# Recommendation tower: ids spread by matmul, another order of gram rounds, and gram matmuls of two samples

## The diff under test

The ids of every table but the first are spread by one matmul of a chosen column of the identity with the transposed ids, into one of two PSUM banks, and ACT copies them from there twice (as they are and shifted). The DRAM scratch and its copies are gone. The first table's comparisons run in two halves. The tables' weights (`w_pairs`) are loaded three rows at a time from the fourth table on, and the mask is built on DVE instead of GpSimd. Tile 1's first gram round stands ahead of tile 0's layer 1, and the later work is in a written-out order. A gram matmul takes two samples, and a round is spread over two banks, with two rounds in flight where there were four.

```diff
-BETWEEN = [(0, 1, 1, 1), (0, 1, 1, 1), (0, 1, 1, 1), (1, 0, 0, 0)]
+LATER = [("rows", 1, 2), ("rows", 1, 3), ("rows", 2, 0), ("rows", 2, 1), ("rows", 2, 2), ("out", 0), ("rows", 2, 3),
+         ("out", 1), ("rows", 3, 0), ("rows", 3, 1), ("rows", 3, 2), ("out", 2), ("rows", 3, 3), ("out", 3)]
...
-            bank = ps_gram[:, (2, 3, 0, 1)[r % 4], 0:GROUPS_PER_ROUND * (F - 1)]
-            return bank.rearrange("p (m g) -> p m g", g=F - 1)
+            banks = ps_gram[:, 2 * (r % 2):2 * (r % 2) + 2, 0:GROUPS_PER_ROUND * (F - 1)]
+            return banks.rearrange("p b (m g) -> p b m g", g=2 * (F - 1))
...
-            sp.wait_ge(s_idsT, 1)
-            sp.dma_start(ids_dram, ids_T[:, :]).then_inc(s_ids_dram, 16)
-            sp.wait_ge(s_ids_dram, 16)
-            spread_ids(SPREAD_ON_PE)
-            first_pairs = 5
             for i in range(RAWS, LOOKS):
                 sp.wait_ge(s_lo, split(i - RAWS))
                 load_table(i)
-                sp.wait_ge(s_oh, compared(i - IDS_BUFS))
-                spread_ids(i)
-                if i >= first_pairs:
-                    n = 5
-                    f0 = n * (i - first_pairs)
-                    for f in range(f0, f0 + n if i + 1 < LOOKS else F - 1):
-                        load_pairs(sp, f, w_pairs, A["W_top1"], s_w1)
+                n = 3
+                f0 = n * (i - RAWS)
+                for f in range(f0, f0 + n if i + 1 < LOOKS else F - 1):
+                    load_pairs(sp, f, w_pairs, A["W_top1"], s_w1)
...
             def ids_out(i):
                 act.wait_ge(s_bc, i + 1)
-                last = copy(ids_all[:, i, 0, :], ps_l[i][:, :])
+                if i >= IDS_BUFS:
+                    act.wait_ge(s_oh, compared(i - IDS_BUFS))
+                b, spread = i % IDS_BUFS, ps_l[i % 2][:, :]
+                last = copy(ids_all[:, b, 0, :], spread)
                 if i:
-                    act.wait_ge(s_consts, 1)
-                    last = act.activation(ids_all[:, i, 1, :], ps_l[i][:, :], ACT.Identity, bias=minus_one[:, :])
+                    last = act.activation(ids_all[:, b, 1, :], spread, ACT.Identity, bias=minus_one[:, :])
                 last.then_inc(s_shift, 1)
-            def shift_ids(i):
-                if i >= IDS_BUFS:
-                    act.wait_ge(s_oh, compared(i - IDS_BUFS))
-                act.wait_ge(s_spread[i - SPREAD_ON_PE], 16)
-                act.activation(ids_all[:, i % IDS_BUFS, 1, :], ids_all[:, i % IDS_BUFS, 0, :], ACT.Identity,
-                               bias=minus_one[:, :]).then_inc(s_shift, 1)
...
+            def spread_ids(i):
+                if i == 1:
+                    pe.wait_ge(s_chosen, 1)
+                    pe.wait_ge(s_idsT, 1)
+                else:
+                    pe.wait_ge(s_shift, i - 1)
+                pe.matmul(ps_l[i % 2][:, :], chosen[:, ONE_HOT[i]:ONE_HOT[i] + 1].to_broadcast([TABLES, P]),
+                          ids_T[:, :], start=True, stop=True).then_inc(s_bc, 1)
...
-                elif r > 3:
-                    pe.wait_ge(s_pk_act, r - 3)
-                    pe.wait_ge(s_pk_dve, r - 3)
+                else:
+                    pe.wait_ge(s_pk_act, r - 1)
+                    pe.wait_ge(s_pk_dve, r - 1)
                 products = gram_psum(r)
                 for m in range(GROUPS_PER_ROUND):
-                    for j in range(SPG):
-                        sample = feat[:, t, (h * GROUPS_PER_ROUND + m) * SPG + j, :]
-                        last = pe.matmul(products[Q * j:Q * j + Q, m, :], sample, sample[:, 0:F - 1],
+                    for j in range(0, SPG, 2):
+                        at = (h * GROUPS_PER_ROUND + m) * SPG + j
+                        samples = feat[:, t, at:at + 2, :]
+                        last = pe.matmul(products[Q * j:Q * j + 2 * Q, m // 8, m % 8, :],
+                                         samples.rearrange("d s f -> d (s f)"), samples[:, :, 0:F - 1],
                                          start=True, stop=True)
...
+                if i == 0:
+                    spread_ids(2)
+                if i + SPLITS < LOOKS:
+                    spread_ids(i + SPLITS)
...
+            transpose_rows(1, 2)
+            grams(0, 0)
+            transpose_rows(1, 3)
+            grams(0, 1)
+            grams(1, 0)
+            layer1(0)
+            transpose_rows(2, 0)
+            grams(1, 1)
+            layer2(0, 0)
+            layer2(0, 1)
+            transpose_rows(2, 1)
+            transpose_rows(2, 2)
+            layer1(1)
+            out_layer(0)
+            transpose_rows(2, 3)
+            grams(2, 0)
+            layer2(1, 0)
+            layer2(1, 1)
+            grams(2, 1)
+            out_layer(1)
+            transpose_rows(3, 0)
+            transpose_rows(3, 1)
+            layer1(2)
+            transpose_rows(3, 2)
+            layer2(2, 0)
+            layer2(2, 1)
+            out_layer(2)
+            transpose_rows(3, 3)
+            grams(3, 0)
+            grams(3, 1)
+            layer1(3)
```

More of the change, by code:

```diff
@@ L105, in dlrm_tower @@
         ids_f = sb("ids_f", [P, TILES * TABLES])
-        ids_T = sb("ids_T", [TABLES, BATCH])
+        ids_T = sb("ids_T", [TABLES, BATCH], fp32r)
         ident = sb("ident", [P, P])
+        chosen = sb("chosen", [TABLES, TABLES], fp32r)
         row_of = sb("row_of", [P, CH])
+        ramp = sb("ramp", [P, GB])
         is_pair = sb("is_pair", [P, GB])
@@ L157, in dlrm_tower @@
         s_bc = sem("s_bc")
-        s_ids_dram = sem("s_ids_dram")
-        s_spread = [sem(f"s_spread{i}") for i in range(SPREAD_ON_PE, LOOKS)]
+        s_chosen = sem("s_chosen")
         s_shift = sem("s_shift")
@@ L175, in dlrm_tower @@
         s_h2 = [sem(f"s_h2{m}") for m in range(2)]
[L177 to L193, removed]
+        early = [("rows", n // len(GROUPS), n % len(GROUPS)) for n in range(len(EARLY_AFTER))]
+        uses = [("look", i) for i in range(LOOKS)] + LATER
         use_of = {u: n for n, u in enumerate(uses)}
@@ L307, in _ @@
                       allow_small_or_imprecise_dtypes=True).then_inc(s_ident, 1)
[L309 to L315, removed]
+            pool.iota(ramp[:, :], pattern=[[-1, GB]], base=0, channel_multiplier=1,
+                      allow_small_or_imprecise_dtypes=True).then_inc(s_ident, 1)
             pool.wait_ge(s_ids, 16)
@@ L343, in in_order, with rows_out @@
             return op(dst.rearrange("n (m j) -> n j m", j=SPG), src.rearrange("n (j m) -> n j m", j=SPG), *args, **kw)
[L345 to L348, removed]
+        def rows_out(eng, copy, t, g):
+            if read_by(("rows", t, g)) is eng:
+                evac_rows(eng, copy, t, g)
         def evac_rows(eng, copy, t, g):
@@ L362, in pack @@
                     m = GROUPS_PER_ROUND
-                    src = gram_psum(ROUNDS * t + h)[Q * j:Q * j + Q, :, GB * k:GB * k + n]
-                    last = copy(pairs[Q * k:Q * k + Q, 0:n, t, j, m * h:m * h + m],
-                                src.rearrange("f m g -> f g m"))
+                    at = (F - 1) * (j % 2) + GB * k
+                    src = gram_psum(ROUNDS * t + h)[Q * j:Q * j + Q, :, :, at:at + n]
+                    dst = pairs[Q * k:Q * k + Q, 0:n, t, j, m * h:m * h + m]
+                    last = copy(dst.rearrange("f g (b m) -> f g b m", b=2), src.rearrange("f b m g -> f g b m"))
             last.then_inc(done, 1)
@@ L409, in _ @@
             ids_out(0)
-            split_hi_first(1, s_raw[0])
             act.wait_ge(s_set, 1)
             copy(ids_T[:, :], ps_gram[0:TABLES, 0, :]).then_inc(s_idsT, 1)
+            split_hi_first(1, s_raw[0])
+            act.wait_ge(s_consts, 1)
             ids_out(1)
             split_hi(1)
+            ids_out(2)
             split_hi(2)
-            shift_ids(2)
             for i in range(LOOKS):
@@ L420, in _ @@
                     split_hi(i + SPLITS)
-                    shift_ids(i + SPLITS)
+                    ids_out(i + SPLITS)
                 if i in EARLY_AFTER:
@@ L446, in layer2_out @@
                     .then_inc(s_h2[1], 1)
[L448 to L458, removed]
+            rows_out(act, copy, 1, 2)
+            pack(act, copy, 0, 0, (2, 3), s_pk_act)
+            rows_out(act, copy, 1, 3)
+            pack(act, copy, 0, 1, (2, 3), s_pk_act)
+            pack(act, copy, 1, 0, (2, 3), s_pk_act)
+            h1_out(0)
+            rows_out(act, copy, 2, 0)
+            pack(act, copy, 1, 1, (2, 3), s_pk_act)
+            layer2_out(0)
+            rows_out(act, copy, 2, 1)
+            rows_out(act, copy, 2, 2)
+            h1_out(1)
+            out_layer_out(act, copy, 0)
+            rows_out(act, copy, 2, 3)
+            pack(act, copy, 2, 0, (2, 3), s_pk_act)
+            layer2_out(1)
+            pack(act, copy, 2, 1, (2, 3), s_pk_act)
+            out_layer_out(act, copy, 1)
+            rows_out(act, copy, 3, 0)
+            rows_out(act, copy, 3, 1)
+            h1_out(2)
+            rows_out(act, copy, 3, 2)
+            layer2_out(2)
```

(109 more changed lines are left out.)

21 lines of the change are left out of this document (7 added, 14 removed).

## What the kernel has to compute

```python
e = jnp.stack([tbl_0[ids[:, 0]], ..., tbl_25[ids[:, 25]]], axis=1)
combined = jnp.concatenate([dense_features[:, None, :], e], axis=1)     # 512 x 27 x 128
interactions = jnp.einsum('bfd,bgd->bfg', combined, combined)
iu, ju = jnp.triu_indices(27, k=1)
z = jnp.concatenate([dense_features, interactions[:, iu, ju]], axis=1)
h = jnp.concatenate([z, dense_features], axis=1)                        # 512 x 607
h = jnp.maximum(h @ W_top1 + b_top1, 0.0)                               # 512 x 512
h = jnp.maximum(h @ W_top2 + b_top2, 0.0)                               # 512 x 256
y = h @ W_top3                                                          # 512 x 1
```

## Where the time went without the edit

| | before |
|---|---|
| median of 3 runs | 143.27 us (140.83 to 144.07) |
| the profiled execution | 142.57 us, its span 140.7 us |
| busy PE / DVE / ACT / POOL | 111.9 / 70.0 / 59.5 / 69.7 us |
| granted clock of PE, mean | 0.926 |
| DMA moved | 14.78 MB, mean 105 GB/s |
| chain that ended last: DMA `pairs<-ids_dram` | 24% of the span |
| chain that ended last: PE `ps_l` L644 (layer 1) | 23% |
| chain that ended last: PE `ps_gram` L616 (gram) | 9% |

### Its profile

How to read it: one execution, slowest core, us unless ns; L and a number is a source line. 1 busy time by engine, 2 the same in 40 slices (tenths; PEclk the granted TensorE clock), 3 DMA queues, 4 the chain that set the end, 5 groups by cost and what they waited for, 6 DMA issues and landing times.

```text
span 140.7 us, 3782 instructions
## 1 busy us (share of the span) xinstructions
PE 111.9 (80%) x1609; PEld 97.1 (69%) x1609; DVE 70.0 (50%) x150; ACT 59.5 (42%) x129; POOL 69.7 (50%) x76
## 2 busy tenths in 40 slices
PE   5994879998099859595658999879787997559991
PEld 5773667786077538464548998779676996559991
DVE  3398699892364673997353005811086003650110
ACT  3634276753326383893650116541258112571001
POOL 4788787787787777877777777600000000000000
PEclk9999999999956999999755799999999999995999
DMA  3793899999999999932122221100000000000000
GB/s 93 217 256 100 214 244 237 232 211 231 203 228 222 219 214 195 308 92 56 49 56 61 56 55 50 54 23 0 0 5 5 5 0 0 5 5 0 5 0 1
DMA packets 7461, 14.78 MB, mean 105 GB/s; under 512 B 2260, under 2 KB 2780, under 8 KB 7445
## 3 DMA queue, kind: packets, MB, share of 16 engines
q1 hardware_dynamic: 5397, 10.35, 31.9%
q0 software_dynamic: 2048, 4.20, 13.0%
HBM read 14.48 MB, written 0.06 MB: 103 GB/s over the span
## 4 chain that ended last, share of the span: by engine, by line
PE 43%; DMA 30%; ACT 9%; DVE 8%; issue 7%; SPq 1%; ACTq 0%; DVEq 0%
DMA pairs<-ids_dram 24%; PE ps_l L644 23%; PE ps_gram L616 9%; DVE one_hot L495 5%; ACT pairs L371 4%; DMA ids_dram<-ids_T 4%; PE ps_x L593 2%; PE ps_l L657 2%; DMA table<-in_tbl_dram 2%; ACT pairs L386 2%; PE ps_x L574 2%; DVE pairs L465 1%; PE ps_x L576 1%; ACT feat L371 1%; PE ps_x L668 1%
## 5 line engine op out<-in xcount | busy, mean ns | idle before, releaser
L325 POOL DMA_INDIRECT rows<-in_tbl_dram,ids_i x64 | 68.1, 1064 | 20.2 <-issue 19.2
L574 PE MATMUL ps_x<-one_hot,table_hi 125*128 125x512 f32 x80 | 33.8, 422 | 6.9 <-ACT feat L371 4.4
L576 PE MATMUL ps_x<-one_hot,table_lo 125*128 125x512 f32 x80 | 32.6, 408 | 0.0
L644 PE MATMUL ps_l<-pairs,w_pairs 128*128 128x128 f32 (+1 forms) x224 | 31.3, 297 | 0.9 <-DVE pairs L465 0.9
L644 PEld LDWEIGHTS ps_l<-pairs,w_pairs 128*128 128x128 f32 (+1 forms) x224 | 29.9, 213 | 1.1 <-issue 1.1
L495 DVE TENSOR_SCALAR one_hot<-pairs,row_of 125x1024 fp32r<-125x1024 f32 (+1 forms) x44 | 28.1, 702 | 4.6 <-ACT pairs L386 4.6
L574 PEld LDWEIGHTS ps_x<-one_hot,table_hi 125*128 125x128 f32 x80 | 15.9, 199 | 12.8 <-ACT feat L371 7.3
L465 DVE COPY pairs<-ps_gram 32x112 f32<-32x112 f32 x64 | 16.5, 258 | 13.2 <-PE ps_gram L616 12.4
L371 ACT ACTIVATE pairs<-ps_gram 32x112 f32<-32x112 f32 x64 | 16.0, 250 | 14.9 <-PE ps_gram L616 14.3
L518 DVE TENSOR_SCALAR h<-ps_l,cols 128x128 f32<-128x128 f32 x11 | 4.2, 379 | 31.4 <-PE ps_l L644 31.3
L371 ACT ACTIVATE table_hi<-table 125x1024 fp32r<-125x1024 f32 (+1 forms) x11 | 10.8, 983 | 18.2 <-DMA table<-in_tbl_dram 18.2
(11 more groups left out here) (47 smaller groups left out, 64.8 us busy)
## 6 DMA issues: line engine op xcount, KB each, us to landing
table<-in_tbl_dram SPq DMA_DIRECT2D x9, 448.0 KB
pairs<-ids_dram SPq DMA_DIRECT2D x8, 256.0 KB, 11.5
w_pairs<-in_W_top_dram SPq DMA_DIRECT2D x26, 64.0 KB
rows<-in_tbl_dram,ids_i POOLq DMA_INDIRECT x64, 7.7
w_dense<-in_W_top_dram SPq DMA_DIRECT2D x2, 256.0 KB, 15.0
w<-in_W_top_dram SPq DMA_DIRECT2D x1, 512.0 KB, 17.1
table<-in_tbl_dram SPq DMA_DIRECT2D x9, 52.0 KB
table<-in_tbl_dram SPq DMA_DIRECT2D x2, 224.0 KB
```

Of the source, the lines that this page charges most:

```text
L325: pool.indirect_dma_start(rows[:, at, t % ROW_BUFS, :], None, A[f"tbl_{GATHER[at]}"], bass.IndirectOffsetOnAxis(ap=ids[:, col:col + 1], ax ...
L574: pe.matmul(ps_x[bank_of(use)][:, :], table_hi[:, b, c * D:c * D + D], hot, start=(c == 0), stop=False)
L576: last = pe.matmul(ps_x[bank_of(use)][:, :], table_lo[:, b, c * D:c * D + D], hot, start=False, stop=(c == CH - 1))
L644: last = pe.matmul(ps_l[n % 2][:, n // 2 * P:n // 2 * P + P], w, x, start=(c == GB), stop=(c == GB - 1))
```

## Expected

The prediction took the kernel as bound by DMA around the ids. From 143.3 us it subtracted 8.5 (lookups), 4 (order of rounds) and 0.5 (two-sample grams), about 130 us; it said 129.5, range 124 to 136.

## Measured

The kernel now needs 10.1% less time.

| | before | after |
|---|---|---|
| median | 142.66 us (140.83 to 144.07, 4 runs) | 127.26 us (127.02 to 129.53, 4 runs) |
| ratio, 95% interval | | 0.899 [0.889, 0.909] |
| profiled execution, its span | 142.57 us, 140.7 us | 127.1 us, 125.3 us |
| last lookup ends (in the span) | 62.6 us | 54.6 us |
| from there to the end ("tower" below) | 78.1 us | 70.7 us |

The time fell by 15.4 us. Executions of one kernel spread by up to 8 us, with a lower granted clock in the longer ones, so a time is given as the median with the range of all. By the two spans, 8.0 us of that are gained before the last lookup ends and 7.4 us behind it.

A forecast was written before the change was run, and what follows sets the result against it.

The forecast's parts named there:

- The lookup stage: Ten table lookups: 4.6 us a table with ids spread by matmul, ending near 54 us, 8.5 us gained.
- The reason given for it: Lookup stage: bound by DMA around the ids, its chain of waits holding two id-row copies of 13.24 and 15.69 us.
- The 4 us taken for the new order of gram rounds: Behind the lookups: gram rounds placed ahead of or between layers cover part of the packing waits, 4 us gained.
- The two-sample grams: Gram rounds: half as many matmuls, twice as wide, equal to 1 us better overall; 0.5 us in the sum.
- PE's idle time as one sum: Behind the lookups: TensorE has some 62 us of work and idles 13 to 15 us.
- The gathers as a floor: GpSimd gathers until about 91 us, last rows near 97, about 25 us of work behind: floor near 122 us.
- The way to a slower kernel: Two-sample gram matmuls not running beside each other: round 3.5 us instead of 1.8, adding 14, about 146 us; slower 0.03.

## Afterwards

### Why the prediction was right, and where its sum was wrong

The forecast was 129.5 us, between 124 and 136, faster. Measured were 127.26 us against 142.66, a ratio of 0.899 [0.889, 0.909].

The main cause is in two halves. First, the id copies left the DMA engines: a kernel with the ids by matmul and the old grams and order took 133.2 us (131.0 to 133.5) against 141.5 (137.3 to 145.3) for the kernel before on the same chip, and its lookups ended at 53.5 us instead of 62.6. Second, gram matmuls of two samples took away stalls of PE inside the gram rounds and the half clock behind them: with the old order and the new ids, putting them in takes the time from 133.2 to 128.6 us (128.2 to 129.7), and the stretch behind the lookups from 77.1 to 71.8 us. The new order of rounds gives the last 1.3 us (128.6 to 127.3). These steps compare medians taken on different chips, on which the kernel before took 141.5 to 142.7 us, so each is good to about a microsecond.

- **The lookup stage was sized rightly: 8.5 us forecast, 8.0 measured.** I had taken 4.6 us a table and an end near 54 us; the trace after shows 4.66 us from one table's spread of ids to the next and an end at 54.6, with PE busy throughout. PE bounds the stage now.
- **The reason given for it was half right.** The prediction read the 13 to 16 us copies in the chain as what the lookups wait for. With eight copies of the same size left in the queue, and nobody waiting for them, the lookups still ended at 58.9 us, and the kernel took 135.3 us; with the copies in use again it was 60.3 us and 135.2 us. The stage moves 220 to 230 GB/s as it is, so 2.1 MB more delay the tables as much as the ids. Of the 5.7 us by which the real copies move the end of the stage, 4.3 us are the volume. The split holds for the profiled executions; the times of both kernels spread over 5 to 7 us, and by their shortest ones (130.4 and 133.1 us, after 127.0) the volume is nearer to half.
- **The 4 us taken for the new order of gram rounds were too many: it measures 1.3 us.** With the old order put back into the changed kernel the time was 128.6 us. The new order covers the packing ahead of layer 1 of tiles 0 and 1 only; ahead of tile 2's and tile 3's, PE still idles 1.4 and 2.3 us for it. With one-sample grams the new order even seems to cost 2.4 us, by medians whose ranges overlap.
- **The two-sample grams, put down as equal to 1 us better, were the step that failed.** They are worth 4.6 us by the medians with the old order and 8.3 us with the new one (one sample put back: 135.6 us). I compared only undisturbed rounds. By that measure they are worse: 2.05 us a round against 1.76, 2.3 us over eight rounds. What I passed over were these "issue" rows between and inside gram rounds in the chain before, and the clock of 0.50 from 70 to 75 us behind the first two:

```profile
65.77 1.83 issue
67.60 0.55 PE ps_x L593 x3
68.15 0.73 PE ps_gram L616 x53
...
70.06 1.54 issue
71.60 0.32 PE ps_gram L616 x3
...
121.30 1.41 issue
122.71 0.62 PE ps_gram L616 x41
```

I had subtracted PE's idle time as one sum and put it down to packing.

- **What the stalls are.** In a one-sample round PE runs through 128 matmuls and 128 weight loads in 1.8 us. In the three kernels with such stalls, a 16 KB packet on the instruction queue stands 2.2 to 2.9 us ahead of each moment at which PE goes on, and between two neighbouring stalls PE and its weight loader start 253 to 256 instructions, as many as such a packet brings (3218 instructions in 13 packets before, unrecorded ones left out), in 3.8 to 4.2 us. With dummy transposes strewn between the same one-sample matmuls, PE's waits without a releaser fell from 6.8 to 1.3 us, and the time rose by only 0.4 us for 8.4 us more of busy PE. With as many instructions at half the pace (3.9 us a round) there were almost none. So it is instructions used faster than they arrive. Why a block takes so long to arrive is not shown.
- **The clock is a part of the price, and was not in the sum.** Layer 1 of tile 0 took 9.44 us before and 7.34 after, tile 3's 8.88 and 7.16: 3.8 us together, half of the 7.4 us gained behind the lookups. With one-sample grams alone put back it was 9.97 and 9.69 us again. Stalls are not all that it falls behind, though: with the ids by DMA it fell to 0.76 from 110 to 115 us, with each two-sample matmul split in two to 0.67 from 105 to 110 us, and neither has stalls of this kind there. How much of the 4.6 to 8.3 us is stall and how much clock was not separated by a run of its own.
- **The gathers as a floor: wrong.** I let PE wait for gathered rows landing near 97 us, with 25 us of work behind them. The last rows' transposes stand at 105.2 us, long after; PE's own work and the packing set the end.
- **The way to a slower kernel did not come.** The way was that the wider matmuls no longer run beside each other and a round doubles. It takes 2.05 us, not 3.5. Whether two of them run beside each other no run shows apart. (By its own terms that rival came to 144 us, not 146.)

The total came out 2.2 us below the forecast because two wrong terms, 2.7 us too much for the order and at least 4 us too little for the grams, partly cancelled; the kernel before measured 0.6 us less in the comparison than the 143.3 us the sum began with. The terms as written gave 130.3 us, and 0.8 us more was taken off without a reason. So the lookup half was foreseen, and the closeness of the total is in part luck: the stalls, and the clock behind them, that make up most of the other half were not in it.

### What to carry to other kernels

A stage whose DMA engines are busy throughout pays for bytes even where nobody waits for them: look at the rate before believing the name of the copy in the chain, and move redundant traffic to an engine with room. Rows "issue" of 1 to 2 us inside a run of tiny matmuls are worth a look at the instruction queue: fewer, larger instructions can win even where each piece of work takes longer, and what they save is the stall and the clock behind it. Measure an order change together with the instruction form it was made for, as what it is worth can depend on it.

### What the runs showed of the hardware that was not expected

- In these gram rounds the time of a small float32 matmul went with the width of its weights and hardly with its moving columns: with 64 weight columns a recorded matmul took 30 ns at 26 moving columns (3.87 us for 128) and 32 ns at 52 (2.05 us for 64); with 32 weight columns it took 15.7 ns (1.29 us for 82).
- TensorE can run out of instructions: rounds of 256 in 1.8 us stalled for up to 2.3 us each, with one 16 KB instruction packet 2.2 to 2.9 us ahead of each restart. Neighbouring restarts stand 253 to 256 instructions and 3.8 to 4.2 us apart.
- Eight broadcast copies of 256 KB that nobody waits for moved the end of the lookup stage by 4.3 us.
- Dummy transposes that raised TensorE's busy time by 8.4 us (112.5 to 120.9) cost 0.4 us by the medians.
- In the trace after, the first lookup's matmuls take 0.43 us each from 8.6 to 13.3 us and 0.23 us from then on, though the granted clock of that window (8 to 20 us) is given as 1.00. With one sample a gram the same window is given as 0.86.
